# End of an attention and feed-forward kernel: two row tiles' ffn products held back, the last four tiles as a pipeline, and every engine's order written out

### Which function is being tuned?

```python
x = L0_attn_x                                    # (4, 4096, 1024) f32
x = x + layernorm(attn(layernorm(x)))            # 16 heads of 64
x = x + layernorm(layernorm(x) @ W[idx] + b[idx])
# attn: q, k, v = heads(y @ Wq + bq), ...        (1024 x 1024 each)
#   att = softmax(mask(q k^T / 8)); out = (att v) @ Wp + bp
#   mask: causal, and every fourth key left out
# idx = argmax(log_softmax(logits) + gumbel(u)), one of 8 matrices W
```

### What does the change do?

The F products of tiles 10 and 11 leave the fill of the last block and are put behind its last value product, in a PSUM buffer that tile 12's to 15's products do not need yet, with a bias row as in the tail. The O products of tiles 12 to 15 are no longer begun together and ended together: each tile is begun and ended in turn. The transposes of tiles 12 to 15 get staging and destination buffers of their own, tiles 14 and 15 residual buffers of their own. In the last sum of tiles 10 to 15, ScalarE now scales and shifts straight from PSUM into a buffer, and GpSimd adds the residual (VectorE for tile 15); before, VectorE scaled and added and ScalarE shifted. The scheduler is gone: each engine's order is a string of letters, a letter for a kind of job, a number for repeats.

```diff
     for s in range(2, 12):
         mid += o[s] + f[s - 2]
-    mid += f[10] + f[11]
     return mid
+def end_stream():
+    out = [("tailf", 10), ("tailb", 12), ("tailf", 11), ("taile", 12)]
+    for s in TAIL[3:]:
+        out += [("tailb", s), ("taile", s)]
+    return out + [("tailf", s) for s in TAIL[2:]]
...
-PE_Q, DVE_Q, ACT_Q, POOL_Q, SP_Q = make_order()
+NAMES = {
+    "pe": {"f": "fill", "q": "qk", "p": "pv"},
...
+            "d": "zadd", "t": "zstat", "x": "x1", "X": "xstat", "L": "ln3", "F": "fadd", "S": "fstat",
+            "i": "final", "h": "finish", "T": "tailfs", "A": "tailz", "I": "tailx", "D": "tailadd"},
...
+ORDER = {
+    "pe": ("f43qqf7qpfqpfpqppfpqpqpqf5pf7ppqfppf4ppqpf4pqqf4ppqppqf13ppqqpfffpqppfffppqppfpfffqpf4ppqqppf4pqqf4ppqqf"
...
+           "pfpqpfqppfpqpfpqpfqpfpqfppqppqppfqfpqpfpqpfppqfppqfffp4f14"),
...
+           "ddXohLiFFtShyxddXtiLzohoFFSxXddtoyixLFFoShizXhddtoLxXFFySozLTiohoATIAAIAIIT4D"),
...
+           "yzobtaitailililltatatata"),
...
+           "ftzbobzobfzobzozbozbobzoirbrzruoburzuosbrzuosbzruozblsrwusobuzrosbruszrousbrzusobrsuruaesrnaennna4"),
+}
...
-    tail_ps = [pjs[:], sps[0][:], sps[1][:], yab[:].rearrange("p (a f) -> p a f", a=2)]
+    tail_ps = [pjs[:], pjs[:], sps[0][:], sps[1][:], yab[:].rearrange("p (a f) -> p a f", a=2), pjs[:]]
+    tmp = [ff, bfb, zf, bpb, ff, bfb]
...
+        def tail_end(s):
+            PE.wait_ge(s_ynorm, 64)
+            for eh in range(2):
+                PE.matmul(tail_ps[s - 10][:, eh, :], QY[:, 3, 7, 128 * (s - 12):128 * (s - 11)],
+                          wpb[:, 7, 512 * eh:512 * eh + 512], start=False, stop=True).then_inc(s_ot, 1)
+        def tail_f(s):
+            if s == 10:
+                PE.wait_ge(s_brow, 96)
+                PE.wait_ge(s_fadd, FADD_N[9, 1])
+            if s == 11:
+                PE.wait_ge(s_tdone, 2)
...
-        def tail_last(s):
-            j, x = s - 12, xr[s % 4]
-            V.wait_ge(s_tfroot, 3 * j + 1)
             for eh in range(2):
-                V.scalar_tensor_tensor(out=half, in0=tail_ps[j][:, eh, :], scalar=tst[:, j, 47:48], in1=half,
-                                       op0=ALU.mult, op1=ALU.add).then_inc(s_tfin, 1)
...
         def tail_out(s):
             A.wait_ge(s_tfroot, 3 * j + 3)
+            if s == 10:
+                A.wait_ge(s_fin, 20)
+            if s >= 14:
+                A.wait_ge(s_tadd, 2 * (s - 13))
             for eh in range(2):
-                A.wait_ge(s_tfin, 2 * j + eh + 1)
-                A.activation(out=half, in_=half, func=AF.Identity, bias=tst[:, j, 52:53],
-                             scale=1.0).then_inc(s_tdone, 1)
+                A.activation(out=tmp[j][:, 512 * eh:512 * eh + 512], in_=tail_ps[j][:, eh, :], func=AF.Identity,
+                             bias=tst[:, j, 52:53], scale=tst[:, j, 47:48]).then_inc(s_tdone, 1)
...
+        def tail_add(s):
+            x = xr[row_place(s)]
+            for eh in range(2):
+                G.wait_ge(s_tdone, 2 * (s - 10) + eh + 1)
+                G.tensor_tensor(out=x[:, 512 * eh:512 * eh + 512], in0=x[:, 512 * eh:512 * eh + 512],
+                                in1=tmp[s - 10][:, 512 * eh:512 * eh + 512], op=ALU.add).then_inc(s_tadd, 1)
...
-                if key >= 14:
-                    S.wait_ge(s_ft, 2 * (key - 13))
+            elif kind == "tailturn":
+                S.wait_ge(s_tln, key - 11)
+                if key == 15:
+                    S.wait_ge(s_ft, 2)
+                S.dma_start(out=ln3sT[key - 12][:], in_=ln3s[key % 2][:], transpose=True).then_inc(s_tturn[key - 12], 16)
```

More of the change, by code:

```diff
@@ L224 @@
[L224 to L231, removed]
@@ L242, in jobs_of @@
[L242 to L264, removed]
-        else:
[L266 to L269, removed]
@@ new lines, with keys_in_turn, job, after_unit @@
+LOADS = [("wk", 0, 0), ("wk", 0, 1), ("wk", 1, 0), ("wk", 1, 1), ("wv", 0, 0), ("wv", 0, 1),
+         ("wq", 0, 0), ("wq", 0, 1), ("wv", 1, 0), ("wv", 1, 1), ("wq", 1, 0), ("wq", 1, 1)]
+def keys_in_turn():
+    turn = {e: {} for e in ("pe", "dve", "act", "pool", "sp")}
+    def job(engine, kind, *keys):
+        turn[engine].setdefault(kind, []).extend(keys)
+    def after_unit(u):
+        if u[0] in "KQV":
+            job(evictor(u), "evict", u)
+        elif u[0] == "N":
+            job("dve", "square", u)
+            job("dve", "norm", u)
+            if u[1:] in (("Q", 0, 0), ("Q", 0, 1)):
+                job("dve", "bound", (0, u[3]))
+            if u[1:] in (("K", 3, 1), ("K", 5, 1), ("K", 7, 1)):
+                job("dve", "bound", (u[2] // 2, 2))
+        elif u[0] == "C":
+            job("dve", "cmax", u[1:])
+            job("act", "croot", u[1:])
+            job("dve", "negc", u[1:])
+        else:
+            job("dve", "zadd" if u[0] == "O" else "fadd", u[1:])
@@ L365, in jobs_of @@
-    job("sp", "brow", 0, ("biasrow", 1))
-    job("sp", "biases", 0, ("made", ("V", 7, 2, 1)))
-    for s in range(4):
-        job("sp", "resid", s, ("biases", 0), ("exp", first + 4 + 6 * s))
-    job("pool", "bf", 0, ("made", ("V", 7, 2, 1)), ("exp", first + 30))
-    job("dve", "ones", 0, ("apply", 39))
-    attention = []
-    for s in range(2 * NP):
-        k, parts = STEPS[s]
-        t, hp = k // 8, k % 8
-        new = s == 2 * FIRST[k]
-        opens = new and (hp == 0 or k == 4)
-        half = hp // 4 if t == 0 else 2
-        e = 3 if k == 0 else 7
-        job("pe", "qk", s, ("exp", s - 2) if s >= 2 else None,
-            *((("evict", ("K", 2 * t, e)), ("evict", ("K", 2 * t + 1, e)), ("evict", ("Q", t, e))) if opens else ()))
-        job("act", "exp", s, ("qk", s), ("exp", s - 1) if s else None, ("pv", (s - 4, 1)) if s >= 4 else None,
-            ("negc", (t, half)) if opens else None)
-        if masked(s):
-            job("pool", "mask", s, ("exp", s), ("load", 5), ("mask", s - 1) if s and masked(s - 1) else None)
-        which = (0, 1) if s + 3 < 2 * NP else (2,)
-        job("pe", "pv", (s, which[0]), ("mask" if masked(s) else "exp", s), ("ycopy", k - 1) if new and k else None,
-            ("ycopyb", k - 1) if new and k else None,
-            ("evict", ("V", 2 * t + 1, 2, 1)) if opens and k else None,
-            ("ones", 0) if opens and t == 3 else None,
-            *[("evict", ("V", p[0] // 3, p[0] % 3, 0)) for p in parts if k == 0],
-            *([cleared(i) for i in range(LEAD - 4, LEAD) if bank(i) > 1] if s == 0 else []))
-        if which[1:]:
-            job("pe", "pv", (s, 1), ("pv", (s, 0)))
-        if s < 3:
-            attention.append(("qk", s))
@@ L397, in jobs_of @@
-    for s in range(2 * NP):
-        if s + 3 < 2 * NP:
-            attention += [("pv", (s, 0)), ("qk", s + 3), ("pv", (s, 1))]
-        else:
-            attention.append(("pv", (s, 2)))
-    for k in range(32):
-        last = 2 * LAST[k] + 1
-        summed = ("pv", (last, 1 if last + 3 < 2 * NP else 2))
-        job("dve", "ycopy", k, summed, ("ynorm", (k - 2, 1)) if k >= 2 else None)
-        job("act", "ycopyb", k, summed, ("ynorm", (k - 2, 1)) if k >= 2 else None)
-        by = "sp" if k < 31 else "act"
-        job(by, "zrow", k, ("ycopy", k), ("ycopyb", k))
-        job("dve", "zinv", k, ("zrow", k))
-        job(by, "zout", k, ("zinv", k))
-        job(by, "zback", k, ("zout", k), ("ynorm", (k - 1, 1)) if k else None)
-        for hd in range(2):
-            job("dve", "ynorm", (k, hd), ("zback", k))
@@ L414, in jobs_of @@
-    for kind in IN_TURN:
-        keys = sorted(key for name, key in jobs if name == kind)
-        for before, key in zip(keys, keys[1:]):
-            jobs[kind, key][3].append((kind, before))
-    return jobs, lead, fills, attention
-URGENT = {"ycopy": 3.6, "evict": 2.8, "exp": 0.2, "mask": 12.7, "bound": 5.9, "cmax": 3.0, "croot": 5.2,
-          "negc": -9.1, "zrow": -5.4, "zinv": -0.4, "zout": 17.2, "zback": 9.9, "rstd": 0.5, "final": 2.6,
-          "fadd": -4.7, "store": 2.1, "zstat": -4.1, "x1": -6.3, "resid": 10.4, "stats": -1.7, "weights": 9.5,
-          "turn": 7.4, "x1root": -9.4, "ln3": -6.7, "finish": -4.4, "zroot": -12.4, "zadd": 7.1, "xstat": 5.1,
-          "ones": -14.6, "square": 2.2, "feature": 2.0, "fstat": 0.7, "apply": 3.3, "ynorm": 0.6, "froot": -1.9,
-          "norm": 2.5, "token": 1.8, "load": -1.9, "brow": -2.8, "wf": 0.3, "bcol": -2.2, "biasrow": 7.8,
-          "ycopyb": 0.5, "wp": -6.9, "bf": -6.0, "biases": -2.0}
@@ L428 @@
-PACE = [0.644, 1.111, 0.827, 1.02]
-IDLE = [-0.09, 0.1, 0.05, 0.01]
-SWITCH = 0.1
-def lay_out(jobs, lead, fills, attention):
-    landed = {("token", i): x for i, x in LOADED.items()}
-    landed.update({("weight", w): x for w, x in WEIGHTS.items()})
-    free = {e: 0.0 for e in ("pe", "dve", "act", "pool", "sp")}
-    queue = {e: [] for e in free}
-    open_ = {e: {} for e in free}
-    left, follow, ended, pipe = {}, {}, {}, 0.0
-    streams = [list(attention), lead + [x for f in fills for x in f]]
-    at = [0, 0]
-    size = [len(f) for f in fills]
```

(221 more changed lines are left out.)

290 lines of the change are left out of this document (76 added, 214 removed), and 1 row of the table NAMES.

### Where does the old version spend its time?

The page is one execution under the profiler, slowest core; times in us unless marked ns, Lnnn a source line. Parts: engine busy times, 40 slices in busy tenths (PEclk is TensorE's granted clock), DMA queues, the critical chain, the costliest instruction groups (busy, mean ns, idle before and its releaser), DMA issues.

```text
span 725.5 us, 17666 instructions; the slowest of 8 cores (718.7 to 725.5 us)
## 1 busy us (share of the span) xinstructions
PE 656.3 (90%) x5678; PEld 354.1 (49%) x5691; DVE 416.5 (57%) x744; ACT 514.9 (71%) x600; POOL 193.3 (27%) x367
## 2 busy tenths in 40 slices
PE   1599979999899999999999999989999999999956
PEld 1354434445565565455655554544555555555412
DVE  4356567987775443443242323474767767676396
ACT  3344254235678888789989998888789899889146
POOL 1112142334532322211212233341531331322100
PEclk9999999999999999999999999999999999999979
DMA  8999379775461311301122223442242233324314
GB/s 198 157 209 181 84 177 204 186 175 143 108 161 32 87 33 31 61 17 31 35 41 47 46 45 61 103 133 59 94 128 88 59 106 89 89 74 118 102 30 145
DMA packets 82470, 71.91 MB, mean 99 GB/s; under 512 B 61776, under 2 KB 68176, under 8 KB 82384
## 3 DMA queue, kind: packets, MB, share of 16 engines
q1 hardware_dynamic: 73088, 59.38, 31.5%
q0 software_dynamic: 8928, 11.14, 10.2%
q10 hardware_dynamic: 368, 0.27, 0.2%
HBM read 60.66 MB, written 8.52 MB: 95 GB/s over the span
## 4 chain that ended last, share of the span: by engine, by line
PE 61%; ACT 11%; DMA 10%; issue 8%; DVE 7%; POOL 3%; DVEq 0%; ACTq 0%; SPq 0%; POOLq 0%
PE pj L900 20%; PE yab L1026 18%; PE pj L945 11%; ACT Pr L1458 9%; PE sps L968 7%; DMA wkb<-wk 3%; DMA zb<-zscr 2%; POOL Pr L1605 2%; PE yab L945 2%; DMA wvb<-wv 1%; PE sps L970 1%; DMA xq<-xq 1%; PE pj L1077 1%; DMA zr<-yev 1%; PE pj L950 1%
## 5 line engine op out<-in xcount | busy, mean ns | idle before, releaser
L1458 ACT ACTIVATE Pr<-sps,negc 128x1024 bf16<-128x1024 f32 (+1 forms) x416 | 425.6, 1083 | 91.2 <-PE sps L970 86.7
L1026 PE MATMUL yab<-Pr,Vsb 64*65 64x512 bf16 (+3 forms) x1900 | 265.1, 344 | 12.5 <-ACT yev L1465 4.9
L1026 PEld LDWEIGHTS yab<-Pr,Vsb 64*65 64x65 bf16 x1900 | 117.4, 106 | 103.3 <-issue 57.8
L968 PE MATMUL sps<-QY,Ksb 64*128 64x512 bf16 (+2 forms) x480 | 152.9, 340 | 4.6 <-ACT Pr L1458 3.1
L970 PE MATMUL sps<-QY,Ksb 64*128 64x512 bf16 (+2 forms) x480 | 153.9, 342 | 0.0
L1605 POOL TENSOR_TENSOR Pr<-Pr,mk_sb 128x172 bf16<-128x172 bf16 x192 | 105.1, 566 | 169.8 <-ACT Pr L1458 168.9
L1230 DVE TENSOR_TENSOR QY<-yev,zb 64x512 bf16<-64x512 f32 x64 | 45.7, 713 | 43.6 <-DMA zb<-zscr 42.6
L968 PEld LDWEIGHTS sps<-QY,Ksb 64*128 64x128 bf16 x480 | 43.9, 94 | 52.5 <-issue 28.8
L900 PE MATMUL pj<-wpb,QY 64*128 64x512 bf16 x384 | 54.6, 376 | 0.8 <-DVE ff L1285 0.5
L1132 DVE TENSOR_TENSOR Vsb<-pj,bvb 128x512 bf16<-128x512 f32 x44 | 29.1, 686 | 36.6 <-PE pj L900 30.2
L970 PEld LDWEIGHTS sps<-QY,Ksb 64*128 64x128 bf16 x480 | 43.8, 94 | 1.2
(11 more groups left out here) (190 smaller groups left out, 834.8 us busy)
## 6 DMA issues: line engine op xcount, KB each, us to landing
xin<-xkv SPq DMA_DIRECT2D x21, 512.0 KB, 4.5
xr<-xq SPq DMA_DIRECT2D x16, 512.0 KB, 3.6
zb<-zscr SPq DMA_DIRECT2D x31, 256.0 KB, 3.7
xin<-xq SPq DMA_DIRECT2D x12, 512.0 KB, 5.0
out<-xr SPq DMA_DIRECT2D x12, 512.0 KB, 2.7
wkb<-wk POOLq DMA_DIRECT2D x4, 512.0 KB, 12.1
wvb<-wv POOLq DMA_DIRECT2D x4, 512.0 KB, 8.1
wqb<-wq POOLq DMA_DIRECT2D x4, 512.0 KB, 12.2
```

The source lines that it names most:

```text
L968: PE.matmul(sps[s % 2][:, 0, off:off + w], Ksb[0:64, g, hp, kc:kc + 128], QY[0:64, t, hp, n0:n0 + w], start=True, stop=True, tile_position ...
L1026: mm = PE.matmul(yab[0:65, 512 * hd + n0:512 * hd + n0 + w], Vsb[64 * row:64 * row + 64, c, 65 * h:65 * h + 65], Pr[64 * row:64 * row + 64 ...
L1458: A.activation(out=Pr[:, s % 4, :, 0:wide], in_=sps[s % 2][:, :, 0:wide], func=AF.Exp, bias=negc[:, k:k + 1], scale=0.125).then_inc(s_exp, 1)
```

### How long did it take before?

| | |
|---|---|
| time, median of 3 | 730.04 us (729.83 to 730.88) |
| profiled execution | 726.94 us, span 725.5 us (cores 718.7 to 725.5) |
| 640 to 672 us | PE 31.29, ACT 28.61, DVE 22.19 us busy |
| 672 to 690 us | PE 16.21, ACT 1.89, DVE 6.72 us busy |
| 690 to 726 us | PE 19.37, ACT 19.29, DVE 26.96 us busy; granted clock 0.81 |
| last fill piece ends | 664.50 us |
| last value product ends | 674.74 us |
| scaled outputs of the last head pair | 687.22 us |
| residual and statistics of tile 15 done | 706.95 us |
| last F matmul ends | 718.34 us |

### What happened to the run time?

Change in run time: -2.7%.

The changed kernel takes 710.73 us (705.41 to 712.01) beside 730.46 us (729.83 to 731.06): a ratio of 0.973, interval 0.9673 to 0.9787, 19.7 us less. The forecast was 726.0 us within 721.5 to 730.5: the direction held, the time lies 11 us under the range. The profiled execution took 705.41 us, the shortest of the four; a fifth execution on record took 714.85 us. Some executions of a kernel are in a slower state, in which the cores of a die show a lower granted clock; all times and ratios here are of the others.

The account below looks back on a forecast made before the run. The prediction took TensorE to pace the last block's attention, ScalarE once the fill ran out, and VectorE to set the end. Sum: 730.0 - 6 (last block) + 2 (tail) = 726.0 us, range 721.5 to 730.5.

Parts of the forecast that it names:

- The change acts in two places: Whole kernel: effects only in the last block (6 us earlier) and the tail (2 us longer); no term for earlier blocks.
- 6.9 us of TensorE time leave the last block, of which 6 us come off.: Last block: 16 F pieces taken out are 6.9 us of TensorE time; last value product 6 us earlier, pacing being imperfect.
- the spreading of the rest: Last block: the new order spreads the remaining fill to the end, where the last seven or so steps had none.
- the way to the other side that the prediction named: Last block: pacing no better, removed pieces leave slack on TensorE alone, only the longer tail remains; 733 us; slower given 0.15.
- Some 3 us are unused because the last seven steps have no fill.: End of last block: the last seven or so steps had no fill, leaving some 3 us of TensorE unused.
- The tail gets 2 us longer.: Tail: VectorE's added statistics, later O products and tile 15's longer chain, less sums removed, make it 2 us longer.
- the longer chain of the last tile: End of tail, tile 15: shift before ScalarE's two passes, then the addition, about 1 us more.

### Why was the prediction right in direction and wrong in size?

The forecast was 726.0 us, a last block 6 us shorter and a tail 2 us longer; 710.7 us were measured. The main cause: the change wrote out a new order for the whole program, not only for its end, and the new order of the lead (the first projections) and the first three blocks gives about four fifths of the gain of 19.7 us. With that order alone put into the kernel before, it took 715.4 us instead of 730.4, a ratio of 0.9786 (interval 0.9748 to 0.9824). With that order alone taken out of the changed kernel, it took 727.2 us instead of 710.7.

**"The change acts in two places", the last block and the tail.** This step failed. The change's text says that strings replace the scheduler on every engine, but the sum of the prediction had no term for the first 458 of 725 us, and gave no reason for that, as if the old order went on there. That part measured about 15 us. By the stages of the profiled executions (medians over the cores) it is 4.4 us in the second block and 3.6 us in the third, the same within 0.1 us in the two kernels that have the new order on all engines there, and some 2 to 8 us in lead and first block, where executions of one order differ by up to 3.8 us among themselves. That the direction held was in part luck: most of the gain came from a part that the forecast left out.

**What the new order does there.** It takes away waits of TensorE: in the second and third block TensorE waited 8.5 us before, 7.0 of them for copies of sums, masks and evictions, and 2.2 us after (0.7 of them), and its busy time fell by 2.9 us. It is not a better place for the fill pieces as such, nor an earlier place for the copies as such. With TensorE's old order and the other engines' new one these two blocks lasted 256.3 us, where they lasted 254.9 us before and 246.8 us in the changed kernel. With TensorE's new order and the others' old one they were slower still: 3.6 us more than before even when the seam, the place where the two orders meet, is left out. So here the order on one engine was good only together with those of the other four. That an engine works its queue in turn is seen at such a seam, in the kernel before with the new order up to the second block: on VectorE a copy of a finished sum stood behind normalizations that waited for transposes, and TensorE waited 14.5 us for it. The Trainium skill, PSUM — Partial Sum Buffer, section Engine vs sequencer instructions, says that the queues of ScalarE, VectorE and GpSimd are strict FIFO; this trace agrees, with those 14.5 us.

**"6.9 us of TensorE time leave the last block, of which 6 us come off."** The block became 8.8 us shorter (214.7 to 205.9 us, medians over the cores). Taking the two tiles out was not enough by itself; it needed the spreading of the rest, which the prediction also named. With the two tiles held back and the old order kept on all engines the block lasted 212.7 us and the kernel 729.6 us, no difference from before (ratio 0.9995). The fill then ran out 22 us before the last value product's end; in 15.9 us of that stretch ScalarE was busy throughout and TensorE 13.1 us, and over the block TensorE's idle time rose from 7.6 to 10.1 us. With the new order spreading what fill is left the block lasted 207.0 us even behind the old order of the earlier blocks. So the way to the other side that the prediction named, slack on TensorE alone, is real: it came true in the kernel with the two tiles out and the old order kept.

**"Some 3 us are unused because the last seven steps have no fill."** A misreading. The chain that ended last had its last fill pieces at 663.19 us, but it shows only the work on that chain; the fill's own matmuls go on to 669.1 us, 5.6 us before the last value product's end, and from 657 to 672.9 us TensorE was busy 15.54 of 15.90 us. So some 0.4 us were unused there, not 3. The line of the table before, "last fill piece ends 664.50 us", is that of the chain and not of the trace.

**"The tail gets 2 us longer."** Right in the total: from the last exponential to the end 52.7 us became 54.2 us in the medians and 52.6 us became 54.6 us on the slowest core. The parts were not all as forecast. On the slowest core the way through DRAM to the scaled outputs grew by 0.3 us, from there to the last F matmul's end by 1.6 us, and behind it by nothing: 5.0 us both times, where 1 us more had been counted for the longer chain of the last tile. In these 1.6 us a gain is counted that no term had: TensorE's granted clock was at its lower level (1.2 GHz, half of 2.4) for 10.2 us before and during tile 12's F product in the kernel before, and for 3.4 us during it in the changed one, and that product took 5.7 us instead of 6.8. Ahead of it, from the scaled outputs on, TensorE had been busy 3.6 of 12.7 us before and 12.9 of 15.3 us after. The tail's rebuilding by itself gained nothing, as the sum said; what it allowed is that the last block got shorter.

**The range.** It reached 4.5 us down, set by how well the last block might be paced. No part of it stood for an effect outside the two stretches that had been looked at.

Not settled: how the lead's and first block's share divides among the engines, and what each moved job is worth. Both would need more spliced orders, each with a seam of its own. No run has the last block's new order with the two tiles left in, so what its spreading gives alone is not known; TensorE's busy time there fell by 9.5 us (207.1 to 197.6), 2.6 us more than the 6.9 us taken out, and why is open, as it is for the 2.9 us in the second and third block.

### What carries over to other kernels?

When a change replaces the order of work of a whole program, compare the orders from their beginning, not only where the change's words point; a term of zero for the part that seems untouched needs a reason too. Work taken off a bounding engine shortens a stretch only if what remains is spread over it: here 6.9 us taken out gave 2.0 us with the old pacing and 7.7 to 8.8 us with the new. And when orders of different engines over one stretch are mixed from two schedules, expect little of the gain and a stall where they meet: here 1.9 us of 10.0 one way, 3.6 us lost the other way, and one stall of some 15 us. Mixed by stretch, new up to the last block and old behind it, the new order gave its full share.

### What did the runs show of the hardware that was not expected?

GpSimd and VectorE held each other up near the end. A mask of 172 elements on GpSimd, 494 ns in the median of that stretch, once took 2450 ns, and TensorE waited 1.2 us for it; in that time VectorE did a normalization, a residual sum and a small product. Later a VectorE subtraction that took 747 ns in the kernel before took 1.75 us while GpSimd did its new additions, on each of the eight cores (1.74 to 1.79 us); masks of 2.4 us or more stand on three of them. Of the changed kernel, the masks from 640 to 652 us by tile, then VectorE's timeline during the long one, then both engines' at the subtraction; last the subtraction in the kernel before:

```profile
L1399 POOL TENSOR_TENSOR Pr<-Pr,mk_sb x6: 472/494/2450, 645.1 to 650.0; 128x172 bf16<-128x172 bf16 x6
```

```profile
645.20 0.80 DVE L1066 TENSOR_SCALAR ln<-xr,xst 128x1024 bf16<-128x1024 f32 x1
645.92 1.27 DVE L1049 SCALAR_TENSOR_TENSOR xr<-zf,zst,xr 128x1024 f32<-128x1024 f32 x1
...
647.11 0.46 DVE L1051 TENSOR_TENSOR sml<-zst 128x1 f32<-128x1 f32 x1
```

```profile
659.81 2.93 POOL L1424 TENSOR_TENSOR xr<-xr,ff 128x512 f32<-128x512 f32 x2 [4.75 <-ACT ff L1306]
...
661.54 1.75 DVE L1099 TENSOR_SCALAR xr<-xr,sml 128x1024 f32<-128x1024 f32 x1
```

```profile
L1307 DVE TENSOR_SCALAR xr<-xr,sml 128x1024 f32<-128x1024 f32 x12 | 9.0, 747 | 1.0
```

The Trainium skill, SBUF — State Buffer, section Who interferes with whom, says that GpSimd's pair of SBUF ports is also VectorE's second pair, an exclusive lock: where a VectorE instruction needs that pair too, whoever issues first has it for the whole instruction and the other blocks. The trace agrees that one is held until the other is done: the mask that began at 645.11 us ended at 647.57 us, when VectorE's three operations did, and the subtraction ended 0.55 us after the second addition (662.74 us). Who came first it does not settle: by its start the mask was 0.09 us ahead of VectorE's normalization, and it was the mask that was held. So an addition given to GpSimd, 1.26 us for 512 elements a row where VectorE took 0.69, is not free beside VectorE.
